# Image attention in a fused transformer kernel: scores per pair of heads over 32 channels, masks by parity, key rotation on other engines, other PSUM banks

### Which function is being tuned?

```python
t_len, bsz, e = query.shape            # 64, 324, 128; query = layernorm(h)
scaling = HD ** (-0.5)
q = (query @ Wq.T + bq) * scaling
k = query @ Wk.T + bk
v = query @ Wv.T + bv
split = lambda x: x.reshape(t_len, bsz * H, HD).transpose(1, 0, 2)
q, k, v = (split(q), split(k), split(v))
...
q = q * cos + _rotate_half(q) * sin
k = k * cos + _rotate_half(k) * sin
scores = jnp.einsum('bqd,bkd->bqk', q, k)
w = jax.nn.softmax(scores.astype(jnp.float32), axis=-1)
attn = jnp.einsum('bqk,bkd->bqd', w, v)
return attn @ Wo.T + bo
```

### Which lines change?

Scores are computed per pair of heads: 32 channels (rows `own` of the array) are contracted against one position's 64 keys, so the score tile holds no foreign half, and a query copy needs masking only by parity (two copies in place of eight, one instruction on GpSimd). Sixteen matmuls of 64 moving columns replace sixteen of 128. Keys get their bias on ScalarE and their table multiplication on GpSimd; queries stay on VectorE. Maxima, differences, exponentials, transposition, weighing and division are done in two halves of two head pairs, each instruction over 512 elements. Values stand at 33 columns per head half, so a weighing matmul has 66 moving columns in place of 128. Banks are dealt anew: scores take banks 0 to 3, turned probabilities and turned heads share bank 4, weighed values and the output bank 5, queries and values bank 6, keys and turned rows bank 7. The order of every engine's queue changes. In the diff the longer stretches of removed lines are left out; they stand in the kernel above.

```diff
--- before.py
+++ after.py
@@ -266,37 +266,43 @@
     G = NT // 2
     N = 2 * P
     NP = 4
+    PAIRS = NH // 2
+    W33 = 2 * HD + 1
     with Scope(nc, "at0") as s:
         wq, wqr, wk, wkr, wv, wo = [s.sb(n, [P, E]) for n in ("wq", "wqr", "wk", "wkr", "wv", "wo")]
-        cols = s.sb("cols", [P, 5 + NH])
+        cols = s.sb("cols", [P, 5 + 2])
         rope = s.sb("rope", [P, 4 * B])
         bo = s.sb("bo", [P, N])
         xn = s.sb("xn", [P, N])
         xt = s.sb("xt", [P, NP, 2, B])
         q1, q2, k1, k2 = [s.sb(n, [P, N]) for n in ("q1", "q2", "k1", "k2")]
         q, k = s.sb("q", [P, N]), s.sb("k", [P, N])
...
+        qm = s.sb("qm", [P, NP, 2, B])
+        vb = s.sb("vb", [P, NP, 2, 2 * W33])
+        mx = s.sb("mx", [P, PAIRS, NP])
+        pr = s.sb("pr", [P, 2, NP, 2, B])
+        pt = s.sb("pt", [P, 2, NP, P])
+        rc = s.sb("rc", [P, 2, NP, 2])
         on = s.sb("on", [P, NP, E])
         even, ot = s.sb("even", [P, NP, B]), s.sb("ot", [P, N])
         bank = s.ps("bank", [P, 8, 512])
-        S = [bank[:, n, :].rearrange("p (i t) -> p i t", t=P) for n in range(NP)]
-        PT = bank[:, 0:2, :].rearrange("p a (b c d) -> p a b c d", b=2, c=2)
-        AV = bank[:, 2:4, :].rearrange("p a (b c d) -> p a b c d", b=2, c=2)
-        Q, QR, K, KR = bank[:, 4, 0:N], bank[:, 4, N:2 * N], bank[:, 5, 0:N], bank[:, 5, N:2 * N]
+        S = bank[:, 0:PAIRS, 0:N].rearrange("p r (n b) -> p r n b", b=B)
+        PT = bank[:, 4, :].rearrange("p (n b) -> p n b", n=NP)
+        OT = bank[:, 4, :].rearrange("p (n b) -> p n b", n=NP)
+        AV = bank[:, 5, 0:NP * 2 * W33].rearrange("p (n k d) -> p n k d", n=NP, k=2)
+        Y = bank[:, 5, 0:N]
+        Q, QR = bank[:, 6, 0:N], bank[:, 6, N:2 * N]
         V = bank[:, 6, :].rearrange("p (n e) -> p n e", n=NP)
-        XT = bank[:, 4, 0:N]
-        OT, Y = bank[:, 7, :].rearrange("p (n b) -> p n b", n=NP), bank[:, 7, 0:N]
+        K, KR = bank[:, 7, 0:N], bank[:, 7, N:2 * N]
+        XT = bank[:, 7, 0:N]
         const_in, cleared, ones_set = s.sem("const_in"), s.sem("cleared"), s.sem("ones_set")
...
@@ -337,21 +343,31 @@
             pool.memset(on[:, :, :], 0.0).then_inc(cleared, 1)
             pool.wait_ge(cleared, 2)
             for half in range(2):
-                pool.memset(vb[64 * half:64 * half + 64, :, :, 64 * half + 32:64 * half + 33], 1.0)\
+                pool.memset(vb[64 * half:64 * half + 64, :, :, W33 * half + 2 * HD:W33 * half + W33], 1.0)\
                     .then_inc(ones_set, 1)
                 pool.wait_ge(ones_set, half + 1)
             pool.wait_ge(const_in, 16 * 10)
+            by_nb = lambda a: a[:, :].rearrange("p (n b) -> p n b", b=B)
+            turns = rope[:, :].rearrange("p (k b) -> p k b", k=4)
+            pairs = cols[:, 5:7].unsqueeze(1).unsqueeze(3).broadcast_to([P, NP, 2, B])
             def front(g):
                 pool.wait_ge(normed, 2 * (g + 1))
                 pool.tensor_tensor(h[:, bass.ds(g * N, N)], h[:, bass.ds(g * N, N)], bo[:, :], ALU.add)\
                     .then_inc(bias_added, 1)
...
+                for n, t in enumerate((k1, k2)):
+                    pool.wait_ge(k_biased, 2 * g + n + 1)
+                    pool.tensor_tensor(by_nb(t), by_nb(t), turns[:, 2 + n:3 + n, :].broadcast_to([P, NP, B]), ALU.mult)\
+                        .then_inc(k_turned, 1)
+                wait_for(pool, scored, 2 * g)
+                pool.wait_ge(k_turned, 2 * (g + 1))
+                pool.tensor_tensor(k[:, :], k1[:, :], k2[:, :], ALU.add).then_inc(k_in, 1)
+                wait_for(pool, masked, g)
+                pool.wait_ge(q_turned, 2 * (g + 1))
+                pool.tensor_tensor(q[:, :], q1[:, :], q2[:, :], ALU.add).then_inc(q_in, 1)
+                pool.wait_ge(q_in, g + 1)
+                pool.tensor_tensor(qm[:, :, :, :], by_nb(q).unsqueeze(2).broadcast_to([P, NP, 2, B]), pairs, ALU.mult)\
+                    .then_inc(masked, 1)
             def one(g, before, after, later):
                 if after:
@@ -366,38 +382,43 @@
             def turn_rows_(g):
                 pe.wait_ge(normed, 2 * (g + 1))
-                wait_for(pe, roped, 4 * g)
+                wait_for(pe, k_biased, 2 * g)
                 for t in range(2):
                     last = pe.transpose(XT[:, t * P:(t + 1) * P], xn[:, t * P:(t + 1) * P], c["ident"][:, :])
                 last.then_inc(xt_ps, 1)
-            def project(g):
+            def project_k(g):
                 pe.wait_ge(xt_in, g + 1)
-                wait_for(pe, roped, 4 * g)
-                for ps, wt in ((Q, wq), (QR, wqr), (K, wk), (KR, wkr)):
-                    pe.matmul(ps, wt[:, :], xt[:, :, 0, :], start=True, stop=True).then_inc(qk_ps, 1)
+                pe.matmul(K, wk[:, :], xt[:, :, 0, :], start=True, stop=True).then_inc(k_ps, 1)
+                pe.matmul(KR, wkr[:, :], xt[:, :, 0, :], start=True, stop=True).then_inc(k_ps, 1)
+            def project_q(g):
+                wait_for(pe, v_in, 2 * g)
+                pe.matmul(Q, wq[:, :], xt[:, :, 0, :], start=True, stop=True).then_inc(q_ps, 1)
+                pe.matmul(QR, wqr[:, :], xt[:, :, 0, :], start=True, stop=True).then_inc(q_ps, 1)
             def project_v(g):
-                wait_for(pe, v_in, 2 * g)
+                pe.wait_ge(q_turned, 2 * (g + 1))
                 for n in range(NP):
                     last = pe.matmul(V[:, n, :], xt[:, n, :, :], wv[:, :], start=True, stop=True)
                 last.then_inc(v_ps, 1)
...
+            def score(g):
+                pe.wait_ge(k_in, g + 1)
+                pe.wait_ge(masked, g + 1)
+                wait_for(pe, shifted, 2 * g)
+                for half in range(2):
+                    for n in range(NP):
+                        for r in (2 * half, 2 * half + 1):
+                            own = slice(2 * HD * r, 2 * HD * (r + 1))
+                            last = pe.matmul(S[:, r, n, :], qm[own, n, :, :], k[own, n * B:(n + 1) * B],
+                                             start=True, stop=True)
                     last.then_inc(scored, 1)
             def turn_heads(g):
-                pe.wait_ge(on_in, 2 * (g + 1))
-                wait_for(pe, h_in, g)
+                pe.wait_ge(on_in, 4 * (g + 1))
                 for n in range(NP):
                     last = pe.transpose(OT[:, n, :], on[:, n, :], c["ident"][:, :])
                 last.then_inc(ot_ps, 1)
@@ -409,45 +430,51 @@
                                      start=True, stop=True)
                 last.then_inc(y_ps, 1)
-            def turn_probabilities(g):
-                pe.wait_ge(raised, NP * (g + 1))
-                pe.wait_ge(shifted, NP * (g + 1))
+            def turn_probabilities(g, half):
+                pe.wait_ge(raised, 2 * g + half + 1)
+                if half:
+                    pe.wait_ge(pt_in, 2 * g + 1)
+                else:
+                    wait_for(pe, ot_in, g)
                 for n in range(NP):
...
+                    last = pe.transpose(PT[:, n, :], pr[:, half, n, :, :], c["ident"][:, :])
+                last.then_inc(pt_ps, 1)
+            def attend(g, half):
+                pe.wait_ge(pt_in, 2 * g + half + 1)
+                if half:
+                    pe.wait_ge(on_in, 4 * g + 2)
+                else:
+                    pe.wait_ge(v_in, 2 * (g + 1))
+                    wait_for(pe, h_in, g)
                 for n in range(NP):
...
+                    last = pe.matmul(AV[:, n, :, :], pt[:, half, n, :], vb[:, n, half, :], start=True, stop=True)
                 last.then_inc(av_ps, 1)
             def one(g, before, after, later):
+                score(g)
                 if after:
-                    turn_rows_(g + 1)
-                score(g, (0, 1))
+                    project_k(g + 1)
                 if before:
                     turn_heads(g - 1)
-                score(g, (2, 3))
                 if after:
-                    project(g + 1)
+                    project_q(g + 1)
                 if before:
                     project_out(g - 1)
-                turn_probabilities(g)
+                turn_probabilities(g, 0)
                 if after:
                     project_v(g + 1)
-                attend(g)
+                attend(g, 0)
+                turn_probabilities(g, 1)
+                if later:
+                    turn_rows_(g + 2)
+                attend(g, 1)
             turn_rows_(0)
-            project(0)
+            project_k(0)
+            project_q(0)
             project_v(0)
+            turn_rows_(1)
             run(pe, one)
             turn_heads(G - 1)
             project_out(G - 1)
@@ -459,42 +486,58 @@
             def evacuate_v(g):
                 act.wait_ge(v_ps, g + 1)
-                wait_for(act, av_ps, g)
+                wait_for(act, av_ps, 2 * g)
                 for half in range(2):
                     rows = slice(64 * half, 64 * half + 64)
```

(119 more changed lines are left out.)

### Where does the old version spend its time?

How to read it: one execution, slowest core, us unless ns; L and a number is a source line. 1 busy time by engine, 2 the same in 40 slices (tenths; PEclk the granted TensorE clock), 3 DMA queues, 4 the chain that set the end, 5 groups by cost and what they waited for, 6 DMA issues and landing times. The chain is left out here.

```text
span 5083.8 us, 96509 instructions
## 1 busy us (share of the span) xinstructions
PE 3586.0 (71%) x28153; PEld 3128.4 (62%) x28153; DVE 3171.6 (62%) x8113; ACT 1797.5 (35%) x5556; POOL 1881.2 (37%) x1421
## 2 busy tenths in 40 slices
PE   8699999973059917999999999993052216556555
PEld 8688888873059905888888888883041205444444
DVE  3688888876444476666666666665755799811111
ACT  0233333331024415656666666662020006511111
POOL 0112111212756602444444444442200005478887
PEclk9899999997579957999999999997585556678787
DMA  9300000001112242000000000006643000033333
GB/s 300 139 0 0 0 0 0 0 1 50 53 62 71 68 117 61 21 24 20 24 20 21 23 20 24 20 24 130 164 130 42 0 0 0 3 64 57 60 60 45
DMA packets 351225, 243.76 MB, mean 48 GB/s; under 512 B 74784, under 2 KB 326304, under 8 KB 349760
## 3 DMA queue, kind: packets, MB, share of 16 engines
q1 hardware_dynamic: 256208, 171.14, 12.1%
q0 software_dynamic: 50752, 46.50, 4.6%
q10 hardware_dynamic: 44208, 25.43, 2.0%
HBM read 130.72 MB, written 112.17 MB: 48 GB/s over the span
## 5 line engine op out<-in xcount | busy, mean ns | idle before, releaser
L1416 ACT ACTIVATE at_vb<-at_bank 32x128 f32<-32x128 f32 x2048 | 543.4, 265 | 39.2 <-PE at_bank L1334 0.6
L1342 PE MATMUL at_bank<-at_vb,at_pt 128*80 128x256 f32 x2048 | 528.0, 380 | 0.0
L1508 DVE TENSOR_TENSOR at_om<-at_bank,at_cols 80x256 f32<-80x256 f32 x1024 | 402.7, 413 | 100.1 <-PE at_bank L1342 97.1
L1267 POOL TENSOR_TENSOR at_pr<-at_pr,at_inv 80x640 f32<-80x640 f32 x128 | 162.4, 1269 | 795.3 <-DVE at_inv L1498 795.3
L1516 DVE TENSOR_REDUCE at_ot<-at_bank 128x80 f32<-128x320 f32 x512 | 250.0, 488 | 294.0 <-PE at_bank L1350 294.0
L394 PE MATMUL at_bank<-at_k,at_qm 128*128 128x128 f32 x2592 | 323.8, 278 | 75.7 <-DVE at_qm L527 75.7
L2244 DVE TENSOR_TENSOR ffn_y<-ffn_yps,ffn_x 108x384 f32<-108x384 f32 x64 | 35.7, 558 | 528.0 <-DMA out_dram<-ffn_y,ffn_at 511.6
L394 PEld LDWEIGHTS at_bank<-at_k,at_qm 128*128 128x128 f32 x2592 | 301.8, 192 | 94.8 <-DVE at_qm L527 63.2
L1316 PEld LDWEIGHTS at_bank<-at_kx,at_qm 128*80 128x80 f32 x4096 | 335.1, 153 | 39.5 <-POOL at_qm L1260 6.3
L2176 PE MATMUL ffn_up<-ffn_xt,ffn_wu 128*128 128x324 f32 (+1 forms) x384 | 192.1, 661 | 233.4 <-DVE ffn_xt L2234 187.1
L1316 PE MATMUL at_bank<-at_kx,at_qm 128*80 128x80 f32 (+1 forms) x4096 | 334.4, 235 | 5.4 <-POOL at_qm L1260 5.4
(11 more groups left out here) (284 smaller groups left out, 9400.3 us busy)
## 6 DMA issues: line engine op xcount, KB each, us to landing
tok_x<-in_patches_dram SPq DMA_DIRECT2D x98, 384.0 KB, 3.8
window_rows<-at_y SPq DMA_DIRECT2D x64, 448.0 KB, 3.1
sorted_rows<-wide_turned_rows SPq DMA_DIRECT2D x11, 1056.0 KB, 14.3
ffn_x<-sorted_rows SPq DMA_DIRECT2D x88, 132.0 KB, 2.1
add_y<-token_out SPq DMA_DIRECT2D x18, 576.0 KB, 4.3
h_keep<-front_h SPq DMA_DIRECT2D x6, 1728.0 KB, 15.1
out_dram<-back_h ACTq DMA_DIRECT2D x6, 1728.0 KB, 15.9
expert_rows<-lg_xn SPq DMA_DIRECT2D x54, 192.0 KB, 2.1
```

The source lines that it names most:

```text
L1342: pe.matmul(AV[0:Q8, t, :, :], pt[n % 2][:, t, :, :, :], vb[n % 2][:, t, :, :], start=True, stop=True).then_inc(av_ps, 1)
L1416: act.activation(vb[n % 2][rows, :, w, :], V[rows, :].rearrange("p (t k) -> p t k", t=2), ACT.Copy).then_inc(vb_in, 1)
L1508: dve.tensor_tensor(om[0:Q8, :, VC * t:VC * (t + 1)].rearrange("p w (g d) -> p w g d", g=HH), AV[0:Q8, t, :, :].rearrange("p w (g d) -> p ...
```

### What were the times without the change?

| | |
|---|---|
| median of 3 timed runs | 5083.54 us |
| lowest and highest | 5082.49 and 5088.77 us |
| span of the profiled execution | 5083.8 us |
| PE busy, whole span | 3586.0 us (71%) |
| DVE busy | 3171.6 us (62%) |
| ACT busy | 1797.5 us (35%) |
| GpSimd (POOL) busy | 1881.2 us (37%) |

### Did it help?

Change in run time: -1.5%.

| | before | after |
|---|---|---|
| median | 5083.91 us | 5005.56 us (5005.16 to 5013.22) |
| ratio after to before | | 0.9848, 95% interval 0.9834 to 0.9862 |
| span of the profiled execution | 5083.8 us | 5003.9 us |

The kernel is 1.5% faster. Outside the stage nothing moved: the last 3683 us of both spans hold the same work (PE 2539 and 2535 us, DVE 2115 and 2115 us). The loop went from 11.32 to 10.33 us per group on average (10.30 us in a group at full clock); 81 times 0.99 us is 80 us, which is what the spans show, and the medians differ by 78.

The account below looks back on a forecast made before the run. DVE was taken to end the loop before, PE after, at about 10.9 us per group: 0.5 us less times 81, about 40 us. Between that and 4925 us with overlapping loads, nearer the first: 5030 us, range 4915 to 5095 us.

Parts of the forecast that it names:

- DVE ends the loop before the change: Stage loop before: scoring waits 75.7 us in all for the masked queries, the last thing DVE makes before it.
- If weight loads go one after another, a group takes 10.9 us and about 40 us are gained: Scores on PE: its work hardly shrinks; 10.9 us per group, 0.5 us less, about 40 us over 81 groups.
- 0.5 us of waiting: PE's in-order queue: second half's attention waits for first half's weighing, giving about 10.9 us per group against PE's 10.4.
- A load of 128 columns needs about 0.10 us, so halving the moving columns hardly shrinks PE's work: Scores on PE: 32 instructions each still load 128 weight columns, about 0.10 us against 0.11 to 0.12 per matmul.
- If loads to different row groups overlap, scoring loses another 1.5 us per group and the time is near 4925 us: Scores on PE, favourable case: overlapping loads to different 32-row groups save another 1.5 us per group, near 4925 us.
- DVE falls to about 6.5 us, GpSimd takes about 5 us: Stage, per group: DVE falls from 10.1 to roughly 6.5 us; GpSimd reaches about 5 us, no bound.
- The slower side, idle PE by more handovers: Split into halves: added handovers leave PE idle more than 1.4 us per group, 11.8 in all, 5120 us; slower: 0.16.
- two cases: Scores on PE: loads one after another (about 40 us gained) or overlapping (near 4925 us); forecast between, nearer the first.

### Why was the prediction right in its range and wrong in its reasons?

**The main cause.** The kernel is 78 us faster because the score matmuls of different 32-row groups overlap: 1.61 us per group in place of 4.0 us (two runs of 2.05 and 1.95 us) for the same number of instructions. With the scores contracted over all 128 rows and everything else as changed, they took 3.74 us and the kernel 5109.6 us, 104 us more than the changed kernel and 25 us more than the one before. So the rest of the change, the move of masks and key rotation off VectorE included, earned nothing by itself. With the key rotation back on VectorE the changed kernel took 4998.2 us, 7 us less. The move of the masks did remove PE's wait for the masked queries, 75.7 us over the stage; eight products put into VectorE's queue of the changed kernel behind the residual addition took it to 5318.8 us, but they also stood ahead of normalising and the clock fell to 0.74. That the gain needs VectorE's relief is therefore likely; what share of it the relief carries is not shown.

- *DVE ends the loop before the change*: the trace of before bears out that PE's one long wait was for the masked queries, DVE's last product ahead of the scores. But DVE, with 10.1 us of work in 11.32, was not full: it waited 69.0 us over the stage, 0.85 us per group, for ScalarE to take out the even half of the turned heads. The loop was already held by a chain of handovers, not by one engine's work.
- *If weight loads go one after another, a group takes 10.9 us and about 40 us are gained*: this was the case the forecast stood nearer to, and it was wrong twice. Loads did not go one after another, and where that was forced, by scores over all rows, a group took 11.57 us and the kernel 25 us more than before the change. The step that failed is that PE's work, 10.4 us, and 0.5 us of waiting would give the loop. In that run the chain through the split halves left PE idle 1.0 us (0.45 before the output projection, 0.54 before the second weighing), as much as before the change, beside 10.6 us of work.
- *A load of 128 columns needs about 0.10 us, so halving the moving columns hardly shrinks PE's work*: true of full-height weights. The weighing matmuls were cut from 128 to 66 moving columns and gained nothing, since 8 loads still take 0.97 us (before the change 16 took 1.87 us). For 32-row weights the load is no shorter either, but the step left out that several run side by side. The Trainium skill, "TensorE: Matmul & The Clock Gate", LDWEIGHTS (loading the stationary operand), says that a 32x128 load takes as long as a 128x128 one; the records of single loads agree (188 and 192 ns). What differs is the pace of 32 of them: 0.042 us from start to start with row groups alternating, 0.074 with each row group's matmuls in succession, 0.112 with all rows. At the beginning and the end of that succession, where by the order one row group stands alone, they too follow at 0.11 us; with groups alternating they start in pairs, 7 ns apart. The same page's Part 3: Packing small matmuls — row/col tiling says that a load overlaps a running matmul only if the row group differs. That alternating groups helps is borne out: with each row group's matmuls behind each other the scores took 2.60 us against 1.61. The "only" is not, since full-height instructions keep a pace of 0.11 us both with 128 moving columns (before the change) and with 64 (scores over all rows). If each load waited for the matmul before it, the one with fewer columns would go faster; so loads run beside matmuls of the same rows too.
- *If loads to different row groups overlap, scoring loses another 1.5 us per group and the time is near 4925 us*: the saving on PE was larger, 2.13 us against all rows, yet the kernel took 5005.6 us. The step that failed here is again the 0.5 us of waiting. The missing 80 us are 1 us per group, and the trace names them: PE waits 1.07 us before the output projection and 0.54 us before the second weighing, 1.6 us in place of 0.5. The longer wait comes from the order of ScalarE's queue, where two key biases (0.84 us) stand ahead of the even half of the turned heads, for which the output projection waits. With the even half taken first the wait was 0.44 us and the kernel took 4995.1 us; with two extra matmuls, which nobody reads, in each of PE's waits besides, the group fell to 9.67 us and the kernel to 4953.6 us.
- *DVE falls to about 6.5 us, GpSimd takes about 5 us*: DVE took 8.1, GpSimd 4.6. Normalising (`at_xn`) grew from 46.2 to 142.0 us over the stage, and dividing in halves from 87.3 to 127.1 us (reciprocals 18.9 to 33.6, products 68.4 to 93.5). Normalising grew because it now runs beside GpSimd (see below). In the changed kernel this cost little, as in the group looked at it ended at 603.87 us and the matmul that the next DVE step needs ended at 603.88. With the even half first, where half of these products ran at their old length, DVE's work was 7.3 us.
- *The slower side, idle PE by more handovers*: those handovers came, 1.6 us per group against 0.9 and more than the 1.4 us that this case named, but it left PE's own work at 10.4 us, and that fell by 1.7 us.
- *The clock* was in no term of the sum. In the changed kernel it cost little (0.99 in the stage, 1.00 before). In the variants it decided: with the even half first a mean of 0.92 took back some 40 us, and with the score matmuls in the other order 0.86 added about 90 us.

So 5030 us, 24 us off, was a mean of two cases of which the first is refuted and the second was too hopeful by 80 us. That the measured time lies near it is in good part luck: a PE saving taken too small and a wait taken too short went against each other.

### What carries over to other kernels?

Before counting a smaller contraction as no gain for PE, see whether the 32-row groups alternate in its queue: here the same 32 instructions took 1.6, 2.6 or 3.7 us by rows and order alone. Fewer moving columns gained nothing where full-height loads set the pace (66 in place of 128 in the weighing). When an engine is relieved, walk the chain of handovers in one group and look for work that stands in it only by queue order; and read the granted clock beside every gain, since a shorter chain can be paid back in half-clock stretches.

### What did the runs show of the hardware?

**TensorE's clock.** Idle time alone doesn't foretell it. The kernel before waits once, 0.9 to 1.0 us in 11.3, and holds 1.00; the changed one waits 1.07 and 0.54 us in 10.3 and holds 0.99; the one with the even half taken ahead of the key biases waits only 0.44 and 0.54 us in 9.6 and falls to 1.2 GHz for about 3.4 us in every second group. Filling those two waits with four matmuls that nobody reads ended it. What else in the pattern tips the clock stays open: scores over all rows held 0.98, and 32-row scores with each row group's matmuls in succession 0.86, at nearly the same waits (0.45 and 0.54; 0.56 and 0.54 us). The Trainium skill, "TensorE: Matmul & The Clock Gate", A second HAM failure mode: psum-queue depth-cycling, tells of a kernel in which short idle times between groups of matmuls make the clock oscillate between its two levels; the trace agrees, with a granted clock of 1.00, 0.82, 0.50, 0.83 and 1.00 in successive windows of 2 us from one group with the even half first to the next.

**VectorE beside GpSimd.** The product that normalises took 338 ns (median) before, with GpSimd idle, and 764 ns after, up to 1198. Each of the 116 between 300 and 900 us ended about 0.08 us behind the end of a GpSimd product. Two of them in the changed kernel, and the GpSimd work beside them:

```profile
601.94 0.73 POOL L367 TENSOR_TENSOR at_q<-at_q 128x256 f32<-128x256 f32 x1
602.07 1.80 DVE L554 TENSOR_SCALAR at_xn<-front_h,all_mean,all_rstd 128x128 f32 x2
...
602.75 1.04 POOL L369 TENSOR_TENSOR at_qm<-at_q,at_cols 128x512 f32<-128x512 f32 x1
```

The two end at 603.87, just behind GpSimd's end at 603.79. Where the eight extra products on VectorE moved normalising behind GpSimd's work the median was back at 334 ns. The Trainium skill, "SBUF — State Buffer", Who interferes with whom, calls the port pair that VectorE and GpSimd share an exclusive lock, held for a whole instruction. The trace agrees in that VectorE's product never ended before GpSimd's did; but 0.08 us behind that end is less than the 0.34 us that it takes alone, so not all of it waited.
